# Routing and experts of a transformer block in one program, their constants loaded in self-attention

### What does this kernel compute?

```python
q = _ln(latents, sa_ln_g, sa_ln_b)
x = latents + _mha(q, q, sa_in_w, sa_in_b, sa_out_w, sa_out_b)
qc = _ln(x, ca_q_ln_g, ca_q_ln_b)
kv = _ln(tokens, ca_kv_ln_g, ca_kv_ln_b)
x = x + _mha(qc, kv, ca_in_w, ca_in_b, ca_out_w, ca_out_b)
# _fuse_moe
h = _ln(x, ln_g, ln_b)
logits = h @ rw.T + rb
vals, idx = jax.lax.top_k(logits, K)
gates = jax.nn.softmax(vals, axis=-1)
h1 = jax.nn.gelu(jnp.einsum('nd,efd->enf', hf, fc1_w) + fc1_b[:, None, :], approximate=False)
eo = jnp.einsum('enf,edf->end', h1, fc2_w) + fc2_b[:, None, :]
gathered = eo[idx_f, jnp.arange(N)[:, None], :]
mixed = (gathered * gates_f[..., None]).sum(axis=1).reshape(x.shape)
return x + mixed
```

### What was edited?

The change makes one block of routing and experts and moves twelve loads into self-attention:

- Twelve constants get buffers that live through the whole launch (`fixed_buffers`): the ten of the routing, of which the identity also serves the experts, and the norm's two vectors. SP loads them in self-attention at unit 9 and counts them on `early_consts`. The waits for them at the start of routing (VectorE) and of the experts (TensorE, VectorE) are gone, and so are the ten and the three loads there.
- `route_phase` and `expert_phase` become `route_program` and `expert_program`, two parts of one block. The barrier between them goes. In its place each engine waits at the end of its routing part for what it needs: all for `listed`, which VectorE raises with the last list; SP and POOL for the gates' store too; TensorE for the copied gates and for all 32 weights.
- The gates' store moves from SP to ScalarE's queue, behind the copy that makes what it stores.

```diff
+def fixed_buffers(nc, ctx):
+    shapes = {
+        "rev": [P, E], "tri": [P, P], "ones": [P, P], "tile_no": [1, SLOT_TILES], "token_p": [P, 1],
+        "token_t": [P, TOP, NT], "spare": [P, ROWS], "row_no": [P, ROWS], "place_no": [P, P], "ident": [P, P],
+        "moe_ln_g": [P, DC], "moe_ln_b": [P, DC]}
+    return {n: ctx.enter_context(nc.sbuf_tensor(f"fixed_{n}", shape, F32)) for n, shape in shapes.items()}
...
-    EARLY = 16 * (13 + 2 * len(K_STACK) + 2)
+    EARLY = 16 * (13 + 2 * len(K_STACK) + 2 + len(fixed))
...
+        def load_fixed():
+            for n, tile in fixed.items():
+                sp.dma_start(tile[:], a[n]).then_inc(early_consts, 16)
...
+            if U == 9:
+                load_fixed()
...
             @block.sync
-                for dst, key in ((rev, "rev"), (tri, "tri"), (ones, "ones"), (tile_no, "tile_no"),
-                                 (token_p, "token_p"), (token_t, "token_t"), (row_no, "row_no"),
-                                 (place_no, "place_no"), (spare, "spare"), (ident, "ident")):
-                    sp.dma_start(dst[:], c_dram[key]).then_inc(consts, 16)
...
-                sp.wait_ge(gates_kept, 1)
-                sp.dma_start(gate_rows.rearrange("(t p) a -> t (p a)", p=P), gates_turned[:]).then_inc(gates_stored, 16)
-                sp.wait_ge(w_loaded, 16 * 4 * E)
+            sp.wait_ge(listed, 1)
                 sp.wait_ge(gates_stored, 16)
             @block.scalar
...
+            act.wait_ge(gates_kept, 1)
+            act.dma_start(gate_rows.rearrange("(t p) a -> t (p a)", p=P), gates_turned[:]).then_inc(gates_stored, 16)
+            act.wait_ge(listed, 1)
+        @block.gpsimd
+        def _(pool):
+            pool.wait_ge(listed, 1)
+            pool.wait_ge(gates_stored, 16)
             @block.tensor
...
+            pe.wait_ge(listed, 1)
+            pe.wait_ge(gates_kept, 1)
+            pe.wait_ge(w_loaded, 16 * 4 * E)
             @block.vector
-                dv.wait_ge(consts, 16 * 10)
...
-                step(dv.tensor_tensor(targets[:], tokens[:], spare_i[:], ALU.bitwise_or))
-                own()
+            dv.tensor_tensor(targets[:], tokens[:], spare_i[:], ALU.bitwise_or).then_inc(listed, 1)
+            dv.wait_ge(listed, 1)
...
-                sp.dma_start(ident[:], ident_dram).then_inc(consts, 16)
-                sp.dma_start(g_col[:], ln_g).then_inc(consts, 16)
-                sp.dma_start(b_col[:], ln_b).then_inc(consts, 16)
...
-                pe.wait_ge(consts, 48)
...
-                dv.wait_ge(consts, 48)
...
+def moe_phase(nc, fixed, logits, gate_rows, rows, tokens, targets, tile_expert, w_cut, w_parts, x_dram, out_dram,
+              b1_dram, b2_dram):
+    with ExitStack() as ctx:
+        sem = ctx.enter_context(semaphores(nc, "moe"))
+        shared = {n: sem(n) for n in ("w_loaded", "gates_kept", "gates_stored", "listed")}
+        block = ctx.enter_context(nc.Block())
+        route_program(nc, block, sem, shared, fixed, logits, gate_rows, rows, tokens, targets, tile_expert, w_cut,
+                      w_parts)
+        expert_program(nc, block, sem, fixed, x_dram, rows, tokens, targets, gate_rows, out_dram, tile_expert,
+                       w_parts, b1_dram, b2_dram)
```

More of the change, by code:

```diff
@@ L1846, in _, with route_program @@
                     route(t - 4)
-def route_phase(nc, logits, gate_rows, rows, tokens, targets, tile_expert, c_dram, w_cut, w_parts):
+def route_program(nc, block, sem, shared, fixed, logits, gate_rows, rows, tokens, targets, tile_expert, w_cut, w_parts):
     with ExitStack() as ctx:
@@ new lines, in _ @@
+            step(dv.tensor_scalar(tile_part[:], ps_ids[:, ROWS:2 * ROWS], float(P), None, ALU.mult))
+            own()
+            step(dv.tensor_tensor(number[:], tile_part[:], ps_ids[:, 0:ROWS], ALU.add))
+            own()
+            step(dv.tensor_scalar(row_to[:], number[:], float(-P), 0.0, ALU.add, ALU.max))
+            step(dv.scalar_tensor_tensor(spare_to[:], number[:], 0.0, spare[:], ALU.is_equal, ALU.mult))
+            own()
+            step(dv.tensor_copy(rows[:], row_to[:]))
@@ L2122, in expert_phase, with expert_program @@
+            step(dv.tensor_copy(spare_i[:], spare_to[:]))
+            own()
+            step(dv.tensor_scalar(tokens[:], rows[:], N - 1, None, ALU.bitwise_and))
+            own()
+            dv.tensor_tensor(targets[:], tokens[:], spare_i[:], ALU.bitwise_or).then_inc(listed, 1)
+            dv.wait_ge(listed, 1)
+def expert_program(nc, block, sem, fixed, x_dram, rows, tokens, targets, gate_rows, out_dram, tile_expert, w_parts,
+                   b1_dram, b2_dram):
     (w1h, w1l), (w2h, w2l) = w_parts
@@ new lines, in _, with body @@
+        @block.scalar
+        def _(act):
+            act.preload_act_table(ACT.Gelu)
+            def body(i, u, more2, more1):
+                act.wait_ge(h1_ready[u], i)
+                act.wait_ge(b1_loaded[u], i * 16 + 16)
+                for fc in range(FC):
+                    if fc % HC == 0:
+                        act.wait_ge(up[u], i * 2 + fc // HC + 1)
+                    act.activation(h1[u][:, fc, :], ps_h[fc // HC][:, fc % HC, :], ACT.Gelu,
+                                   bias=b1[u][:, fc:fc + 1], scale=1.0 / W_SCALE).then_inc(gelus[u], 1)
+            pairs(act, body)
```

669 lines of the change are left out of this document (315 added, 354 removed).

### What does the profiler show before the change?

One profiled execution on the slowest core, in us unless ns is written; L12 is line 12 of the kernel. 1 busy time (PEld: TensorE's weight loads), 2 busy tenths in 40 slices (PEclk: granted clock), 3 DMA queues, 4 the chain that ended last, 5 costly groups with the idle time before them and its releaser, 6 DMA issues. The chain is left out here.

```text
span 1652.3 us, 29073 instructions
## 1 busy us (share of the span) xinstructions
PE 1438.2 (87%) x9973; PEld 744.5 (45%) x9974; DVE 1167.1 (71%) x1734; ACT 842.9 (51%) x1709; POOL 757.4 (46%) x516
## 2 busy tenths in 40 slices
PE   5996999999999999999669989772499999999996
PEld 3551222222222222222234545341388888888885
DVE  4758999999999999997155776415566556565653
ACT  2332888888878888888414555420132222322231
POOL 1004999999963400020000111010258878888784
PEclk8996999999999999999877898655599999999998
DMA  3567455665535521220154765436622332323231
GB/s 122 191 206 223 134 164 149 169 188 136 160 122 187 135 60 33 85 66 14 79 116 102 157 146 137 78 100 251 222 46 52 62 52 52 54 54 57 51 56 16
DMA packets 134278, 185.27 MB, mean 112 GB/s; under 512 B 30392, under 2 KB 96889, under 8 KB 133675
## 3 DMA queue, kind: packets, MB, share of 16 engines
q1 hardware_dynamic: 102331, 116.64, 26.5%
q0 software_dynamic: 31856, 67.45, 16.1%
HBM read 108.38 MB, written 72.54 MB: 109 GB/s over the span
## 5 line engine op out<-in xcount | busy, mean ns | idle before, releaser
L1158 DVE TENSOR_REDUCE sa_half_maxs<-sa_psm 128x2 f32<-128x1024 f32 x512 | 604.0, 1220 | 32.1 <-PE sa_psm L1023 23.7
L1142 ACT ACTIVATE sa_p<-sa_pss 128x512 f32<-128x512 f32 x1024 | 533.0, 604 | 91.7 <-PE sa_pss L1066 91.5
L1066 PE MATMUL sa_pss<-sa_q,sa_k 49*128 49x512 f16 x1024 | 312.9, 385 | 7.7
L1081 PE MATMUL sa_pso<-sa_p,sa_v 128*32 128x512 f32 x2048 | 275.2, 609 | 18.0 <-ACT sa_o L1119 9.4
L2361 ACT ACTIVATE moe_h<-moe_psh,moe_b 128x256 f32<-128x256 f32 x312 | 122.2, 474 | 328.0 <-PE moe_psh L2298 328.0
L1023 PE MATMUL sa_psm<-sa_k,sa_q 48*128 48x512 f16 x1024 | 260.5, 394 | 14.1 <-DVE sa_half_maxs L1158 13.7
L1066 PEld LDWEIGHTS sa_pss<-sa_q,sa_k 49*128 49x128 f16 x1024 | 77.9, 94 | 320.6 <-ACT sa_p L1142 265.1
L1441 POOL TENSOR_TENSOR x_o2T<-x_o2T,x_r2T 128x1024 f32<-128x1024 f32 x8 | 18.8, 2346 | 340.0 <-DMA x_r2T<-dram_ca_recips 340.0
L2297 PE MATMUL moe_psh<-moe_hl,w_high 128*128 128x256 f16 x624 | 171.8, 275 | 0.0
L2298 PE MATMUL moe_psh<-moe_hh,w_low 128*128 128x256 f16 x624 | 171.8, 275 | 0.0
L2296 PE MATMUL moe_psh<-moe_hh,w_high 128*128 128x256 f16 x624 | 171.7, 275 | 0.0
(11 more groups left out here) (209 smaller groups left out, 1942.1 us busy)
## 6 DMA issues: line engine op xcount, KB each, us to landing
sa_w_stage<-in_w POOLq DMA_DIRECT2D x32, 512.0 KB, 5.4
dram_sa_v<-qkv_v_sb SPq DMA_DIRECT2D x8, 1024.0 KB, 5.3
dram_sa_qk_parts<-qkv_part SPq DMA_DIRECT2D x16, 512.0 KB, 6.8
sa_v<-dram_sa_v SPq DMA_DIRECT2D x16, 512.0 KB, 7.6
dram_w_high<-sa_w_high POOLq DMA_DIRECT2D x32, 256.0 KB, 2.5
dram_w_low<-sa_w_low POOLq DMA_DIRECT2D x32, 256.0 KB, 3.0
dram_sa_raw<-sa_o SPq DMA_DIRECT2D x4, 2048.0 KB, 9.8
w_high<-dram_w_high SPq DMA_DIRECT2D x16, 512.0 KB, 14.9
```

Of the source, the lines that this page charges most:

```text
L1066: pe.matmul(ps_s[place % SBANKS][:], k_st[u][rows, j0 + j, kt * kp:(kt + 1) * kp], q_st[u][rows, j0 + j, half * HALF:(half + 1) * HALF], s ...
L1081: mm = pe.matmul(ps_o[h * VW:(h + 1) * VW, :], v_st[u][:, kt, v_at:v_at + VW], probs[n % PSLOTS][h][:], start=(kt == 0), stop=(kt == key_t ...
L1142: act.activation(probs[n % PSLOTS][h][:], ps_s[place % SBANKS][:], ACT.Exp, scale=float(DH) ** -0.5).then_inc(read, 1)
L1158: dv.tensor_reduce(half_maxs[U % 2][:, at % 2, :, c], ps_m[z][:], AX_X, ALU.max).then_inc(taken, 1)
```

### What were the times without the change?

| | before |
|---|---|
| runs, us | 1655.13, 1659.92, 1652.9 |
| median, us | 1655.13 |
| profiled execution, us | 1654.09 |
| its span in the trace, us | 1652.3 |
| instructions | 29073 |
| PE busy, share of the span | 87% |
| DVE | 71% |
| ACT | 51% |
| POOL | 46% |
| mean granted clock of TensorE, share of full speed | 0.918 |

### Did it help?

Faster: a run takes 0.79% less time than it did.

The changed kernel took 1642.28 us in the median of 11 runs (1638.18 to 1651.23), the kernel before, beside it, 1657.06 (1651.85 to 1660.08). The ratio, estimated from all runs of both and not from the two medians (which lie 14.8 us apart), is 0.9921, 95% interval 0.9907 to 0.9935: 13.1 us (10.8 to 15.4). Two repeats further down gave 0.9949 (0.9930 to 0.9967) and 0.9923 (0.9899 to 0.9946), so 8.4 and 12.7 us. The forecast was 9.2 us and 1645.9 in a range of 1640.5 to 1653.

The account below looks back on a forecast made before the run. It took the routing lists on VectorE, the weights and the gates' store to end late together before the experts' POOL-bound loop; 5.8 us (constants) plus 3.4 (barrier) made 9.2, from 1655.13 to 1645.9, range 1640.5 to 1653.

Parts of the forecast that it names:

- Constants, 5.8 us: Start of routing: VectorE's 5.85 us wait for the ten constants goes, so the lists end 5.8 us earlier.
- Where the constants go, 0: Self-attention after unit 9: twelve loads take 5.3 us inside 17.6 us of SP's waiting, cost 0.
- The barrier, 3.4 us: Lists' end to first gather: 4.15 us become 0.75 with a wait and a branch, saving 3.4 us.
- rival 2: Jump from routing to experts: the branch's instruction fetch under load costs some 2 us, gain 7.2; chance 0.08.
- What is late next: Experts' start: first gather 9.2 us earlier, first transposes at 1175.1; weights land by 1174.2, 1175.5 at worst, costing nothing.
- Rival 1: First expert tile: weights hold gathers, their landing word or TensorE; gain 4.4 to 8.1 us, taken as 6.5; chance 0.16.
- The loop moves as a block: Expert loop: same instructions in the same order, so the 9.2 us carry through unchanged; 37 gaps still average 11.5 us.
- Rival 3: Expert loop falls into a slower beat; average gap over 11.75 us, at 18 slow tiles 3.2 us slower; chance 0.07.
- The sum: Start of the experts: 5.8 us from constants plus 3.4 from the barrier make 9.2 us.
- The rule weighed in the prediction: Gathers beside weights: DMA engines alternate between queues (gain 9.2), or completion is told behind earlier writes (rival 1's gain).

Follow-up runs that it names:

- the repeat: The kernel before, unchanged, run again as if it were a variant, against itself: ratio 1.0003 (0.9985 to 1.0020).
- the two runs with unused buffers: Kernel before plus the twelve buffers that nothing reads: with the twelve loads at unit 9 ratio 0.9987, without loads 0.9994.
- the run with one block only: Changed kernel, but SP loads the ten constants at the routing's start and VectorE waits for them: ratio 0.9964 to the kernel before.
- the moved wait: Changed kernel with TensorE's wait for the weights moved from ahead of the first transposes to ahead of layer 1: ratio 0.9917 to the kernel before.
- the early constants: Kernel before with the constants loaded at unit 9; two blocks, barrier and the gates' store on SP kept: ratio 0.9955.
- the four runs with GpSimd's products: Changed kernel, GpSimd making each chunk's second product, started early or later, weights' wait in either place: ratios to the kernel before 0.9945, 0.9937, 0.9923, 0.9925.

### Why the prediction came out right, and by how much

- *Constants, 5.8 us.* Lists from 47.1 to 41.3 us after route_zeros: 5.8. Exact.
- *Where the constants go, 0.* SP waits on behind the loads and the placement has not moved. Right.
- *The barrier, 3.4 us (0.75 us left).* 0.95 us left, 3.2 saved. Mis-sized by 0.2; the row that I took, from SP's first experts' transfer to the gather, left out the wait on the lists. The 4.15 us that I started from are the longest of four: the repeat and the two runs with unused buffers have 3.84, 3.57 and 3.80, so the saving is 2.6 to 3.2. The same 0.95 us stands in the run with one block only and in all other runs of the new program, beside full DMA engines and beside emptied ones, so rival 2 (the branch costs 2 us) is out.
- *What is late next.* The transposes follow their rows. I had the weights' last landing at 44.2 to 45.4 us behind route_zeros; the engines were emptied after 42.5. My 14.9 to 16.1 us from the last issue were too long already for the kernel before, where they gave 1177.4 to 1178.6 while the engines were all but empty from 1176. Rival 1 is out by the moved wait as well.
- *"The loop moves as a block."* It does in the first pair: 425.59 and 425.60 us for the 37 gaps, though not gap by gap, and in other profiles of either kernel the loop is some 5 us longer (last section). The loop is a quarter of the span (433 of 1652 us), not the third that I gave it. Rival 3, a slower beat of POOL and VectorE, is out: all fourteen profiles have 11.49 to 11.64 us in the mean of the 37 gaps, under its 11.75. But the loop's start gains 0.95 us more than the first gather does: from there to the first scatter it was 31.14 us and is 30.19. Most of it is the second tile's rows, 6.90 us behind the first gather instead of 7.61, which TensorE turns ahead of the first layer 1. In the repeats of the changed kernel the stretch is 30.3 and 30.6, so the gain there is 0.5 to 0.95. In the prediction I let the 9.2 us pass through this stretch unchanged; this is the term that it lacked. In the halves it is 1.1 us with the early constants and 0.2 with the one block; that the three loads of the experts, all gone in the former and one of them in the latter, held up those rows is argued, not shown.
- *The sum.* 5.8 + 3.2 + 0.95 = 9.95 in the first pair of profiles; over all of the two kernels (82.2 us in the mean of two, 72.6 in the mean of three) 9.6, against 9.2 forecast.
- *The rest.* By time the changed kernel gained 13.1, 8.4 and 12.7 us, 11.4 in the mean; some 2 us more than the stretch. The forecast holds no term for this rest, and spread alone hardly makes it: of the ten comparisons that hold the change or a part of it, nine gain more by time than by the stretch, by 1.3 to 6.4 us, and one (the first repeat) gains 1.2 less; those made on one chip share their runs of the kernel before, so they are fewer than ten witnesses. It could not be pinned down. The front wanders by 8 us between profiles (route_zeros at 1122.7 to 1130.6) with no order by kernel; more of it arises in cross-attention, none of whose instructions is edited (305.0 to 312.2 us from the first x_x to route_zeros), than ahead of it (first x_x at 816.4 to 821.7). The loop has two lengths, as told below. That the loads gain something by themselves is not excluded (0.9976 to 0.9997). The place of the buffers gave nothing that can be told from none.

The rule weighed in the prediction was put on the store, in the end, not on the gathers: at 1131.04 it was issued behind sixteen weight loads of 0.52 MB each, 8.4 MB in all, the first issued at 1122.61, and it had landed 5.7 us later, at 1136.7. From 1122.6 to 1136.8 the engines moved 366 GB/s x 14.2 us = 5.2 MB in all, so at least 3 MB of the weights ahead of it were still to come. The Trainium skill (DMA: Bandwidth & Descriptors, Queues, rings and completion order) has both, the turns between queues and the increment that lands behind earlier writes; the trace agrees with the first, and the second shows no delay here, as the store was told landed ahead of weights issued before it. The gathers prove nothing here, since the weights were in as they began.

### What carries over to other kernels?

Where several things end a phase within 3 us of each other, ask of each half of a change what ends the phase then: the early constants alone gained 5.2 us at the first gather and not 5.8, because a 32 KB store behind 16 MB in one queue ended the phase, then as before, and moved by only 5.2 us. A small store that another engine can issue belongs on that engine's queue (5.7 us instead of 14.7). Measure such a change by the distance between two events around it, which repeated within 0.5 us here, while whole runs of one kernel lie 13 us apart; but such a distance says nothing of what changes outside it, as the rest of 2 us shows.

### What did the runs show beside it?

*VectorE and GpSimd.* Two-input products and compares of VectorE, and its 16-bit product with one value per partition, didn't run beside GpSimd's product at all: 0.55 became 2.66 us, 1.45 became 3.53, and GpSimd's 2.27 became 4.38. The Trainium skill (SBUF — State Buffer, Who interferes with whom) says it in advance: a VectorE instruction with two inputs in SBUF, and a GpSimd instruction that reads SBUF, lock each other out for a whole instruction, and so do GpSimd and a VectorE copy, cast or product with one value in a mode that takes both ports. These rows agree, though they don't show in what mode the 16-bit product ran; by that rule the four runs with GpSimd's products had nothing to win. Which of the two waits can't be read off their starts: VectorE's first product stands 0.04 to 0.05 us ahead of GpSimd's in all four chunks of the first of these runs and ends some 0.35 us behind it.

*A clock that falls in the loop.* The loop is 432.9 to 434.6 us long in nine of the fourteen profiles and 437.6 to 438.1 in five, both kernels in both groups. Most of the difference lies between the first scatters of the 13th and the 16th tile: 35.2 us before and 40.0 in its repeat, 37.2 after and 40.2 in its second repeat. These are windows of the same lengths, begun some 10.6 us behind the 13th tile's first scatter, for the kernel before (first), after (second), the second repeat of after (third) and the repeat of before (fourth):

```profile
1358.24:1393.40 35.16, 33.20 (x303) 29.43 (x301) 20.14 (x26) 9.40 (x24) 27.43 (x18) 1.00 0.28 50
```

```profile
1342.12:1379.37 37.25, 33.20 (x303) 29.42 (x302) 20.03 (x26) 9.40 (x24) 27.17 (x19) 1.00 0.27 47
```

```profile
1347.97:1388.19 40.22, 35.91 (x303) 30.97 (x301) 20.03 (x27) 9.40 (x24) 26.27 (x19) 0.92 0.26 44
```

```profile
1358.79:1398.81 40.02, 35.98 (x303) 30.99 (x302) 20.03 (x27) 9.42 (x24) 26.31 (x18) 0.91 0.24 44
```

and TensorE's longest wait in it, in the same order (waiting line, what for, us in total, times, longest):

```profile
PE moe_psx L2284 <- DMA moe_xs<-dram_xhat,tokens: 1.5, 1, 1.5
```

```profile
PE moe_psx L2278 <- DMA moe_xs<-dram_xhat,tokens: 3.6, 1, 3.6
```

```profile
PE moe_psx L2278 <- DMA moe_xs<-dram_xhat,tokens: 3.9, 1, 3.9
```

```profile
PE moe_psx L2284 <- DMA moe_xs<-dram_xhat,tokens: 3.6, 1, 3.6
```

The same 303 matmuls take 33.2 us at full clock and 35.9 where it falls. In the second repeat, window by window:

```profile
1358.00:1361.00 3.00, 0.00 (x0) 0.00 (x0) 0.99 (x3) 0.00 (x0) 2.29 (x3) 0.87 0.40 67
1361.00:1367.00 6.00, 5.57 (x26) 4.17 (x27) 2.11 (x4) 0.00 (x0) 4.88 (x4) 0.50 0.18 27
```

TensorE stands idle for gathered rows, the granted clock falls to 0.50, the 1.2 GHz level, and stays there for 6 us of work. In the five profiles with a wait of 1.4 to 1.6 us in this stretch the clock didn't fall in it; of nine with 3.6 to 3.9 us it fell in five, by 3 us each. A second such place stands behind the first scatter of the 28th tile. TensorE waits 2.6 to 2.7 us for gathered rows just ahead of it in all fourteen profiles; in four (after, its first repeat, early constants only, weights awaited later) the granted clock stays at 1.00 and the gap to the 29th tile is 12.5 us, in the other ten the mean clock of that gap is 0.88 to 0.93 and it takes 13.9 to 14.2. So the first pair's loops are alike by luck: after is 2.1 us longer in the first place, where it waits 3.6 us and not 1.5, and 1.6 us shorter in the second, where only the kernel before lost the clock. What decides whether the clock falls stays open; the length of the wait alone doesn't.

Does the change meet this less often? Of the five profiles whose routing still loads its constants at its start, four have the long loop (mean of the five 436.8 us); of the nine that load them early, one (434.0). The 2.8 us between the means are about the size of the rest. But the count was made after the fact, on one profile of each run, and the kernels of the main comparison don't show it (one of three, one of two), so it is a lead and no cause shown; only more profiles of the two kernels would tell.
